# Routed experts over 71 tiles of rows in place of 72

### Which function is being tuned?

```python
x = x + _L0_attn_ref(_layernorm(x), ...)
x = x + _L0_ffn_ref(_layernorm(x), ...)      # the routed experts are in here
x = x + _L1_attn_ref(_layernorm(x), L1_attn_W)
x = x + _L1_ffn_ref(_layernorm(x), ...)

def _L0_ffn_ref(x_aD, ...):                  # a = 4096 tokens, D = 256, F = 512, E = 8
    topv_aK, topi_aK = top_k(x_aD @ router_DE, 2)
    ...
    routed_in_EaD = x_aD[None] * gates_Ea[:, :, None]      # gate 0 where not chosen
    mid_EaF = einsum('ead,edf->eaf', routed_in_EaD, w_in_eDF)
    sw_EaF = einsum('ead,edf->eaf', routed_in_EaD, w_swiglu_eDF)
    out_EaD = einsum('eaf,efd->ead', silu(mid_EaF) * sw_EaF, w_out_eFD)
    return shared_out_aD + sum(out_EaD, axis=0)
```

### What was edited?

`SLOT_TILES` becomes 71. Eight counts with a sum of 8192, each rounded up to a multiple of 128, need at most 71 tiles: the sum is a multiple of 128, so the eight paddings add up to a multiple of 128 that is below eight times 128. `over_blocks` now takes an odd count: the loop runs one round of two tiles less (33 in place of 34), and three tiles are written out behind it. The last tile uses buffer 0 in place of 1. With an even count, as in the first stage, `over_blocks` gives what it gave before. The two tables and their scratch rows get one entry less.

```diff
-SLOT_TILES = TOP_K * TOK // P + EXPERTS
+SLOT_TILES = TOP_K * TOK // P + EXPERTS - 1
...
 def over_blocks(eng, count, body):
 
+    pairs = count // 2
     for j in range(2):
         body(j, j, 0)
-    if count > 4:
-        with eng.Fori(1, count // 2 - 1) as n:
+    if pairs > 2:
+        with eng.Fori(1, pairs - 1) as n:
             for j in range(2):
                 body(2 * n + j, j, n)
-    for j in range(2):
-        body(count - 2 + j, j, count // 2 - 1)
+    for i in range(2 * pairs - 2, count):
+        body(i, i % 2, i // 2)
...
                         load(2 * n + j + 2, j)
+                sp.wait_ge(home_ok, SLOT_TILES - 2)
+                sp.wait_ge(x_ok, SLOT_TILES - 2)
+                load(SLOT_TILES - 1, 0)
...
                 for j in range(2):
-                    pool.wait_ge(y_out[j], 16 * (SLOT_TILES // 2))
+                    pool.wait_ge(y_out[j], 16 * ((SLOT_TILES + 1 - j) // 2))
...
-                result(SLOT_TILES - 1, 1, SLOT_TILES // 2 - 1)
+                result(SLOT_TILES - 1, 0, SLOT_TILES // 2)
...
-                turned(SLOT_TILES - 1, 1)
+                turned(SLOT_TILES - 1, 0)
...
-                turn_h(SLOT_TILES - 1, 1)
-                contract(SLOT_TILES - 1, 1)
+                turn_h(SLOT_TILES - 1, 0)
+                contract(SLOT_TILES - 1, 0)
```

### Where does the old version spend its time?

The page is one execution under the profiler, slowest core; times in us unless marked ns, Lnnn a source line. Parts: engine busy times, 40 slices in busy tenths (PEclk is TensorE's granted clock), DMA queues, the critical chain, the costliest instruction groups (busy, mean ns, idle before and its releaser), DMA issues. The chain is left out here.

```text
span 1854.3 us, 30959 instructions
## 1 busy us (share of the span) xinstructions
PE 1626.1 (88%) x10275; PEld 1110.3 (60%) x10276; DVE 922.7 (50%) x1795; ACT 962.0 (52%) x1531; POOL 457.7 (25%) x500
## 2 busy tenths in 40 slices
PE   7769999999999957999559999999668987997998
PEld 5632322322322316888548888888567976896887
DVE  6524433443443436777553333333375554755785
ACT  5459999999999944443332222222133334333332
POOL 0001111210210201555542222222153003001674
PEclk9979999999999987999879999999878997998999
DMA  8991405514514029221231111111212010000001
GB/s 274 268 254 28 86 14 88 87 24 77 87 30 70 18 62 308 79 80 46 76 107 50 50 50 51 51 51 51 88 46 91 1 57 1 1 1 4 24 23 46
DMA packets 79647, 134.44 MB, mean 73 GB/s; under 512 B 11632, under 2 KB 46064, under 8 KB 76400
## 3 DMA queue, kind: packets, MB, share of 16 engines
q1 hardware_dynamic: 72504, 112.00, 23.4%
q0 software_dynamic: 7040, 21.08, 3.6%
HBM read 74.76 MB, written 58.27 MB: 72 GB/s over the span
## 5 line engine op out<-in xcount | busy, mean ns | idle before, releaser
L710 ACT ACTIVATE probs<-ps_s 128x1024 f32<-128x1024 f32 (+3 forms) x640 | 513.8, 954 | 37.2 <-PE ps_s L758 34.2
L775 PE MATMUL ps_o<-probs,V 128*17 128x512 f32 (+3 forms) x2560 | 297.4, 536 | 0.3
L698 POOL TENSOR_SCALAR_AFFINE_SELECT probs<-probs 128x512 f32<-128x512 f32 x128 | 86.8, 680 | 465.5 <-ACT probs L710 461.9
L723 DVE COPY weighted<-ps_o 128x512 f32<-128x512 f32 x32 | 22.1, 690 | 254.7 <-PE ps_o L775 254.7
L1389 DVE COPY slot_hT<-ps_hT 128x512 f32<-128x512 f32 x72 | 49.8, 691 | 196.7 <-PE ps_hT L1432 196.7
L758 PEld LDWEIGHTS ps_s<-Q_even,K_even 50*128 50x128 f32 x640 | 56.1, 186 | 152.1 <-ACT probs L710 130.0
L730 DVE RECIPROCAL inv_denominator<-ps_o 128x512 f32<-128x512 f32 x32 | 107.4, 3358 | 73.8 <-PE ps_o L789 73.8
L758 PE MATMUL ps_s<-Q_even,K_even 50*128 50x512 f32 (+3 forms) x640 | 127.6, 446 | 18.8 <-DMA Q_even<-shift_parts 10.5
L758 PEld LDWEIGHTS ps_s<-Q_odd,K_odd 50*128 50x128 f32 x640 | 55.2, 183 | 140.0 <-ACT probs L710 125.8
L1442 PE MATMUL ps_slot_y<-we_out,slot_hT 128*128 x576 | 136.5, 380 | 1.4 <-DVE slot_hT L1389 0.9
L1922 POOL TENSOR_TENSOR h_lo<-h,h_hi 128x512 fp32r<-128x512 f32 x64 | 89.4, 1413 | 183.8 <-DVE h L1968 183.8
(11 more groups left out here) (279 smaller groups left out, 3950.2 us busy)
## 6 DMA issues: line engine op xcount, KB each, us to landing
qk_stacks<-qk_hi SPq DMA_DIRECT2D x64, 256.0 KB, 3.9
slot_rows<-slots_in SPq DMA_DIRECT2D x72, 128.5 KB
qk_stacks<-qk_lo SPq DMA_DIRECT2D x32, 256.0 KB, 3.9
Q_odd<-qk_stacks SPq DMA_DIRECT2D x8, 768.0 KB
K_odd<-qk_stacks SPq DMA_DIRECT2D x8, 768.0 KB
Q_even<-qk_stacks SPq DMA_DIRECT2D x6, 768.0 KB
K_even<-qk_stacks SPq DMA_DIRECT2D x6, 768.0 KB
X<-x SPq DMA_DIRECT2D x8, 512.0 KB, 4.4
```

Of the source, the lines that this page charges most:

```text
L698: pool.affine_select(out=block_of, in_=block_of, compare_op=ALU.is_ge, fill=0.0, base=0, pattern=[[0, HG], [1, P]], channel_multiplier=-1) ...
L710: act.activation(probs[:, at % PROB_BUFS, 2 * p:2 * p + 2, off:BT], ps_s[:, s % SCORE_BUFS, :, off:BT], ACT.Exp).then_inc(exp_ok, 1)
L775: last = pe.matmul(ps_o[32 * h:32 * h + DH + 1, q % 2, off:BT], k["V"][:, group, SEQ_TILES * b + t, h, :], probs[:, at % PROB_BUFS, h, off ...
```

### How fast was the old version?

| | before |
|---|---|
| time, median of 3 runs | 1855.95 us (1855.9 to 1857.81) |
| the profiled execution's own time | 1856.14 us |
| its span | 1854.3 us |
| its mean granted TensorE clock | 0.943 |
| busy: TensorE | 1626.1 us, 88% of the span |
| busy: VectorE, ScalarE, GpSimd | 922.7, 962.0, 457.7 us |
| experts' tiles, first to last indirect store | 962.0 to 1330.4 us |

### Faster or slower?

The kernel needs nearly the same time, 0.42% less.

| | before | after |
|---|---|---|
| time, first comparison (medians of 6 and 6 runs) | 1856.88 us (1852.46 to 1860.52) | 1848.68 us (1846.08 to 1850.58) |
| ratio, 95% interval | | 0.9958 [0.9945, 0.9971] |
| second comparison (29 and 12 runs, another chip session) | 1853.82 us | 1848.22 us |
| ratio, 95% interval | | 0.9975 [0.9962, 0.9988] |
| span of the profiled execution | 1854.3 us | 1848.7 us |

The kernel became faster. The two intervals overlap between 0.9962 and 0.9971, that is 5.4 to 7.1 us of 1856 us; the predicted 5.2 us (0.9972) lies inside the second interval and just outside the first.

The account below looks back on a forecast made before the run. The prediction took TensorE to set the pace in the experts' stage, so one tile less saves one period: 1855.95 - 5.19 = 1850.76 us. It forecast 1850.8 us, range 1849.0 to 1853.2 us.

Parts of the forecast that it names:

- the predicted 5.2 us: Experts' stage: one tile less takes out one TensorE period, 5.19 us, with nothing overlapping the removed tile.
- main term: Experts' stage: the removed tile saves one TensorE period, 1855.95 - 5.19 = 1850.76 us.
- its second: Stages behind the experts' stage: clock dips may fall on other instructions, a microsecond or so either way.
- What sets the pace, and one tile as one period of it: Experts' stage: TensorE busy for all 51.90 us of ten steady tiles, others wait; input products start 5.19 and 5.20 us apart.
- The same period read from the stores: Experts' stage: 72 indirect stores from 962.0 to 1330.4 us, so 71 periods in 368.4 us, 5.19 each.
- That nothing else in the stage changes: Experts' stage: fill and drain stay, both loop forms run at the same period, shorter tables save too little to count.
- The clock behind the stage: Behind the stage, granted 0.70 and 0.83 in places: work comes 5.19 us earlier, dips may shift, a microsecond or so either way.
- The way to slower: A dip like that at 1500 to 1600 us lengthens by 50 us, costing 8.5 us: 1859.3 us; chance of slower 0.03.

### Why was the prediction right in its main term and short in its second?

**What sets the pace, and one tile as one period of it: right, and the main cause.** The prediction said that TensorE is full in the experts' stage, that everybody waits for it, and that one tile less takes one of its periods, 5.19 us, off the end. The time from the first indirect store to the next stage's first transfer, with kernels that differ in the count of tiles, was 350.1 us with 68 tiles, 355.5 with 69, 363.1 with 70, 366.0 to 367.0 with 71, 371.1 to 371.4 with 72, 376.1 with 73 and 381.9 with 74. That is 31.8 us for the six tiles between 68 and 74, 5.3 each, and the steady period read from the timeline is 5.19 to 5.20 us before and after. The removed tile accounts for 4.3 us by the first trace with 71 tiles, where one store at the start of the stage came 0.7 us late, and for 5.3 us by the second. The price of a tile is its period, whatever the form of the loop. With 70 tiles the stage took 2.2 us more than the count gives, and two late stores hold 1.8 us of it.

**The same period read from the stores: right, in part by luck.** The prediction divided the 368.4 us from the first to the last store by 71 and got 5.19 us. Those 71 distances are not all alike: the store after the 49th comes 6.8 us behind it, and that pause is worth 1.4 us in all; the last store comes 3.4 us behind the one before it, 1.8 us less than a period. The two nearly cancel. The distances of the input products, 5.19 and 5.20 us, are what carries the number.

**That nothing else in the stage changes: right.** Fill, drain and closing are as before: the last store starts 2.8 to 2.9 us ahead of the next stage's transfer with 71 tiles (1327.5 to 1330.3 us) and with 72 (1330.4 to 1333.3 us). An odd count with three tiles written out gave nothing of its own (the stage took 4.8 us more with 73 tiles than with 72, and 10.1 more than with 71), nor did the shorter tables (with tables of 72 entries and 71 tiles run: 1846.5 us against the changed kernel's 1848.2 us in the same rounds).

**The clock behind the stage, "by a microsecond or so either way": the right mechanism, mis-sized.** This is the step that failed, as far as the traces go. The stages behind have the same code in all kernels, and took 520.4 to 521.0 us in all three traces with 72 tiles and 518.0 to 518.4 us in all three with 71, so the term was 2.6 us in the first pair and 2.0 to 3.0 us over all of them, always the same way. TensorE's clock goes with it: between 220 and 270 us behind the next stage's first transfer it was granted 0.81 to 0.82 with 72 tiles and 0.83 to 0.84 with 71, and between 380 and 395 us 0.77 against 0.89, where 45 to 50 matmuls stood against 64 to 66. The sum 5.2 + 2.6 = 7.8 us is that of the first comparison (ratio 0.9958 [0.9945, 0.9971]). The second (0.9975 [0.9962, 0.9988]) is 4.6 us [2.2, 7.1], which agrees with one period alone and leaves 7.8 us out. The 2.6 us are thus measured in the traces and not confirmed by the times. The median of 1848.68 us lay 0.3 us under the lower end of the range, 1849.0, while the kernel before was 0.9 us slower in that comparison (1856.88 us) than the 1855.95 us that the sum started from.

**The way to slower** was a dip of the clock that lengthens. That did not happen with 71 tiles. A kernel with 70 tiles shows it on a small scale: between 220 and 270 us behind the transfer it was granted 0.78, the least of all traces, and the part behind took 521.4 us, the most.

What decides between the two lengths of the part behind is shown in the traces by one sign. TensorE is idle from the end of the experts' stage, and its clock then falls from 2.4 to 1.2 GHz. Where it fell between 1.3 us ahead of the next stage's first transfer and that transfer itself, the part behind took 520.0 to 521.4 us (six traces, with 69, 70, 72 and 74 tiles); where it fell 0.2 to 1.0 us behind the transfer, 517.9 to 518.4 us (five traces, with 68, 71 and 73 tiles). All eleven traces fit. The count has a part in this: from the clock's rise ahead of the stage to its fall behind it passed 378.9 us in all three traces with 72 tiles and 375.5 us in all three with 71, over two sessions each, while the transfer came 379.2 to 379.9 and 374.5 to 375.2 us behind the rise. One tile less brought the transfer 4.7 us nearer to the rise, on the average, and the fall 3.4 us, so the fall changed sides.

The Trainium skill's "TensorE: Matmul & The Clock Gate", in Part 1 on the clock gate, says that the gate's view of TensorE's activity is free-running, so that one and the same kernel meets different amounts of slow work depending on how the two lie at its start; by that rule the part ahead would vary from run to run, and the traces agree: it took 958.0 to 964.9 us in eleven traces of code that differs in nothing there but the tables' length.

Two things stay open. No run moved the stage's end without changing the count, so the step from the sign to the cost is an inference. And a rival was not tested: the chip or the session. Five of the six longer parts were traced on two chips and four of the five shorter ones on a third, where the kernel before was timed and not traced; only the first trace of either kernel stands outside of this. If the kernel before had the shorter part too on that chip, one period a tile is all that its times should show, 5.2 us for 71 tiles and 20.8 us for 68. Measured were 4.6 us [2.2, 7.1] and 18.4 us [14.8, 22.1], which hold these values and leave out the 7.8 and 24 us that the sums of the parts give. Traces of the kernel before on that chip would tell.

### What carries over to other kernels?

In a loop that one engine fills, a round taken out is worth that engine's period; read it from the start-to-start distance of one instruction in the timeline, and add nothing for fill and drain if they keep their form. When a change of 5 us is judged in a kernel whose same code varies by 5 us from run to run, cut the traces into the part ahead, the changed stage and the part behind: the stage alone was good to about 1 us in ten of eleven traces where the whole was not. Trace both kernels on the same chip, so that a difference between the parts cannot be one between chips. And expect that a change of length moves all that follows against the changes of TensorE's clock, which was worth 2.6 us of 1850 in the traces here; with other counts the same part came out 0.4 us longer than with 72 tiles (70 tiles) or 3.1 us shorter (68 tiles), so leave that much room in a range.

### What did the runs show of the hardware?

- The part behind the stage came in two groups, 517.9 to 518.4 us in five traces and 520.0 to 521.4 us in six, with nothing between. A shift of the clock's fall by 0.2 us, from 0.0 to 0.2 us behind the next stage's first transfer, stood between 521.4 us (70 tiles) and 518.0 us (71 tiles, on another chip).
- The stretch at full speed over the experts' stage was 375.5 us long in three traces with 71 tiles and 378.9 us in three with 72, though the rise itself lay between 949.2 and 955.9 us.
- The kernel before against itself gave 1.0004 [0.9992, 1.0017] with 11 and 15 runs: its interval is 0.12 to 0.13% wide to each side, so a difference of 0.1% would not show in it.
- Each kernel has one pause at the same place whatever its count of tiles. In the kernel before, the 50th indirect store starts 6.8 us behind the 49th, in place of 5.19, with nothing in the profile that it waits for; the rows of a later tile then come late, and TensorE waits for them. From its timeline, where the bracket is the idle time before and what ended it:

```profile
1211.69 0.98 POOL L1347 DMA_INDIRECT routed_rows<-slot_y,home_row  x1 [2.28 <-ACT slot_y L1366]
...
1218.49 0.98 POOL L1347 DMA_INDIRECT routed_rows<-slot_y,home_row  x1 [3.89 <-issue]
...
1222.16 0.98 POOL L1347 DMA_INDIRECT routed_rows<-slot_y,home_row  x1 [0.76 <-POOL home_row L1338]
...
1224.42 0.44 PE L1419 MATMUL ps_xT<-ident,slot_rows 128*128 128x128 f32 x2 [0.38 <-DMA slot_rows<-slots_in]
...
1228.69 0.98 POOL L1347 DMA_INDIRECT routed_rows<-slot_y,home_row  x1 [3.49 <-ACT slot_y L1366]
```

The three periods from 1211.69 to 1228.69 us take 17.0 us where three regular ones take 15.6: 1.4 us. All eleven traces have it at this store, 1.3 to 1.6 us each. What holds the store up was not tried.
